# Routed chunks of a mixture-of-experts layer in two batches instead of three

**Trace summary.** How to read it: one execution, slowest core, us unless ns; L and a number is a source line. 1 busy time by engine, 2 the same in 40 slices (tenths; PEclk the granted TensorE clock), 3 DMA queues, 4 the chain that set the end, 5 groups by cost and what they waited for, 6 DMA issues and landing times.

```text
span 712.5 us, 13660 instructions
## 1 busy us (share of the span) xinstructions
PE 631.4 (89%) x3792; PEld 518.6 (73%) x3793; DVE 483.9 (68%) x1223; ACT 344.0 (48%) x673; POOL 462.5 (65%) x471
## 2 busy tenths in 40 slices
PE   2997867888967889999999998999999999999991
PEld 1665655665543469999999998999999976666650
DVE  5458885998742557676767676747366667969674
ACT  7497617763541125455555553555555535422521
POOL 6100007777776657777777777777777777777771
PEclk9999998999988999999999998999999999999996
DMA  7998994111111327777787786788888783311221
GB/s 238 418 430 226 358 402 187 52 45 52 52 52 41 108 81 209 225 218 228 224 226 222 220 222 187 208 230 227 228 229 228 203 240 121 97 52 52 73 59 46
DMA packets 141798, 128.49 MB, mean 180 GB/s; under 512 B 11542, under 2 KB 127086, under 8 KB 141294
## 3 DMA queue, kind: packets, MB, share of 16 engines
q1 hardware_dynamic: 127430, 98.73, 44.7%
q0 software_dynamic: 14336, 29.39, 13.8%
HBM read 56.77 MB, written 71.30 MB: 180 GB/s over the span
## 4 chain that ended last, share of the span: by engine, by line
PE 75%; DVE 15%; ACT 5%; issue 3%; DMA 1%; POOL 1%; DVEq 0%; ACTq 0%
PE GU L839 18%; PE OT L859 13%; PE XT L828 6%; PE HT L848 6%; PE GU L896 5%; PE GU L897 5%; PE XT L905 5%; PE GU L774 2%; PE OT L646 2%; PE GU L775 2%; DVE arena L1252 2%; PE GU L629 2%; PE GU L630 2%; PE MI L790 1%; ACT arena L940 1%
## 5 line engine op out<-in xcount | busy, mean ns | idle before, releaser
L544 POOL DMA_INDIRECT xs_dram<-x1r,slots x224 | 227.1, 1014 | 161.9 <-DVE slots L1354 84.4
L552 POOL DMA_INDIRECT arena<-os_dram,slots x224 | 220.6, 985 | 68.3 <-issue 56.7
L839 PE MATMUL GU<-wgu_sb,arena 128*128 x832 | 143.7, 316 | 0.3
L839 PEld LDWEIGHTS GU<-wgu_sb,arena 128*128 128x128 f32 x832 | 125.5, 192 | 1.6 <-issue 1.0
L1481 DVE TENSOR_TENSOR mlpw_sb<-GU,mlpw_sb 128x352 f32<-128x352 f32 x104 | 54.6, 525 | 103.2 <-ACT mlpw_sb L1093 90.9
L859 PE MATMUL OT<-wd_sb,arena 88*128 x832 | 112.2, 278 | 0.9 <-ACT ol L1103 0.9
L1103 ACT ACTIVATE ol<-OT 128x512 f32<-128x512 f32 x104 | 62.1, 597 | 98.6 <-PE OT L859 96.8
L859 PEld LDWEIGHTS OT<-wd_sb,arena 88*128 88x128 f32 x832 | 102.4, 194 | 2.2 <-issue 1.5
L1093 ACT ACTIVATE mlpw_sb<-GU 128x352 f32<-128x352 f32 x104 | 48.2, 463 | 57.9 <-PE GU L839 56.4
L1490 DVE COPY arena<-HT 88x512 f32<-88x512 f32 x104 | 70.4, 677 | 0.0
L1530 DVE SCALAR_TENSOR_TENSOR x_all<-arena,wk,x_all 128x128 f32<-128x128 f32 x224 | 63.3, 342 | 7.2 <-DMA arena<-os_dram,slots 7.2
(11 more groups left out here) (182 smaller groups left out, 896.2 us busy)
## 6 DMA issues: line engine op xcount, KB each, us to landing
arena<-xs_dram SPq DMA_DIRECT2D x104, 256.0 KB
os_dram<-ol SPq DMA_DIRECT2D x104, 256.0 KB, 2.5
xs_dram<-ol SPq DMA_DIRECT2D x8, 2048.0 KB, 25.7
xs_dram<-ol SPq DMA_DIRECT2D x4, 2560.0 KB, 17.7
wgu_sb<-wgu_dram SPq DMA_DIRECT2D x1, 5632.0 KB
xs_dram<-x1r,slots POOLq DMA_INDIRECT x224, 2.2
arena<-os_dram,slots POOLq DMA_INDIRECT x224, 2.8
wd_sb<-wd_dram SPq DMA_DIRECT2D x1, 2816.0 KB
```

The source lines that it names most:

```text
L544: g.indirect_dma_start(out=xs[b], out_offset=bass.IndirectOffsetOnAxis(ap=slots[:, c:c + 1], axis=0), in_=x1r[:, t, :], in_offset=None).th ...
L552: return g.indirect_dma_start(out=gbuf[:, c % 2, i, k, :], out_offset=None, in_=os[batch_of(c)], in_offset=bass.IndirectOffsetOnAxis(ap=sl ...
L839: ins = mm(GU[:, 2 * r + i // 2, (i % 2) * 2 * I:(i % 2 + 1) * 2 * I], xg[:, r, i * P:(i + 1) * P], wgu_sb[:, bass.ds(at[i], 2 * I)], star ...
```

**Old kernel.**

| what | value |
|---|---|
| median of 3 runs | 717.45 us (712.3 to 717.82) |
| the profiled execution | 714.34 us |
| its span in the profile | 712.5 us |
| TensorE (PE) busy | 631.4 us, 89% |
| VectorE (DVE) busy | 483.9 us, 68% |
| ScalarE (ACT) busy | 344.0 us, 48% |
| GpSimd (POOL) busy | 462.5 us, 65% |
| scatters (L544) | 224, busy 227.1 us, 2.2 us from issue to landing |
| gathers (L552) | 224, busy 220.6 us |
| store of a quad (`os_dram<-ol`) | 2.5 us from issue to landing |
| chain that ended last | PE 75%, DVE 15%, ACT 5%, issue 3% |

**Computes.**

```python
rw = _route(x, gate_w, gate_bias)          # (4096, 64), 8 experts of 64 per token
expert_out = jax.vmap(lambda gw_, uw_, dw_: _mlp(x, gw_, uw_, dw_))(Wg, Wu, Wd)   # I = 88
routed = jnp.einsum('eth,te->th', expert_out, rw)
shared = _mlp(x, Sg, Su, Sd)
out = (routed + shared).reshape(B, S, H)
...
x = _layernorm(x + ffn(x), axis=-1)
```

**Change tried.** Chunks 0 to 2 stay the first batch; chunks 3 to 6 become one batch in place of two. The tiles go from 160 + 128 + 128 = 416 to 160 + 192 = 352, the quads from 104 to 88. The sums of chunks 0 to 2 stand in the quads, those of chunks 3 and 4 in the dense steps, those of chunks 5 and 6 behind the dense steps; the roots for the final layer norm go from three to four groups. The table on GpSimd is rewritten for this order.

```diff
-BATCHES = (3, 2, 2)
+BATCHES = (3, 4)
...
-SUM_AT = (14, 17, 21, 24)
+SUM_AT = (14, 17, 20)
...
-SUMS_IN_DENSE = {8: 4, 22: 5, 36: 6}
-STATS_IN_DENSE = {0: 0, 1: 1, 2: 2, 3: 3, 16: 4, 30: 5, 43: 6}
-ROOT_AT = (5, 31)
+SUMS_IN_DENSE = {9: 3, 25: 4}
+STATS_IN_DENSE = {0: 0, 1: 1, 2: 2, 17: 3, 33: 4}
+ROOT_AT = (5, 35)
...
     for b in range(NBAT):
-        at = max(at, POOL_AT + STEP * FIRST[b + 1] * CT * K + 4.0)
+        if b == 0:
+            at = max(at, POOL_AT + STEP * FIRST[1] * CT * K + 4.0)
         for q in range(Q0[b], Q0[b + 1]):
+            if b + 1 < NBAT and q == Q0[b + 1] - 2:
+                at = max(at, POOL_AT + STEP * FIRST[b + 2] * CT * K + 4.0)
...
+def pool_time(n):
+
+    when = POOL_AT + STEP * n
+    second = SCATTERS + FIRST[1] * CT * K
+    if n >= second:
+        stored = POOL_AT + STEP * SCATTERS + 4.0 + 3.05 * (Q0[2] - Q0[1]) + 4.0
+        when += max(0.0, stored - POOL_AT - STEP * second)
+    return when
...
 def due(n):
 
-    done = [s for s in progress() if s[0] <= POOL_AT + STEP * n - SLACK]
+    done = [s for s in progress() if s[0] <= pool_time(n) - SLACK]
     return done[-1][1:]
...
-ROOTS = ((0, len(SUM_AT)), (len(SUM_AT), NS - 1), (NS - 1, NC))
+ROOTS = ((0, 3), (3, 5), (5, 6), (6, NC))
+ROOT_AFTER = (3, 5, 7, 8)
...
             def final_root(r):
                 lo, hi = ROOTS[r]
-                act.wait_ge(s_cmv, hi)
+                act.wait_ge(s_cmv, ROOT_AFTER[r])
...
-            final_root(2)
-            act.wait_ge(s_ncmean, 3)
-            for t in tiles(NS - 1):
-                final_norm(t, t % CT == CT - 1)
+            for r, c in ((2, NS - 2), (3, NS - 1)):
+                final_root(r)
+                act.wait_ge(s_ncmean, r + 1)
+                for t in tiles(c):
+                    final_norm(t, t % CT == CT - 1)
...
             mean_variance(tiles(NS))
-            inverse_deviation(2)
+            for r, c in ((2, NS - 2), (3, NS - 1)):
+                for k in range(K):
+                    add_round(c, k)
+                dve.wait_ge(s_acc, CT * K * (c + 1))
+                mean_variance(tiles(c))
+                inverse_deviation(r)
             normalize(tiles(NS))
```

**Outcome.** Change in run time: +4.8%.

With two batches the kernel takes 749.46 us (median of 10 runs, 746.74 to 750.76), where the kernel before, run beside it, takes 715.31 us. The ratio is 1.048, with a 95% interval of 1.0455 to 1.0506: slower by 4.8%. The profiled execution has a span of 748.5 us, against 712.5 us.

The account below looks back on a forecast made before the run. GpSimd and TensorE were to wait for each other at two hand-overs: last gathers from 574 us, the last starting at 738 us, plus 11 us tail and 1 us time over span, gave 750 us, between 741 and 758.

Parts of the forecast that it names:

- The wait of TensorE: Before quad 38: TensorE reaches it at 379 us, starts at 415 us after the last scatter, losing 36 of 49 us.
- The rest of TensorE's stage: After the wait: 50 quads take 153 us, some more at low clock, ending about 570 us.
- The start of the last 128 gathers: GpSimd, after the last quad's copy and store: these gathers issue from 574 us.
- The spacing of the gathers: GpSimd's gather queue: 1.29 us from gather to gather, so the last of 128 starts at 738 us.
- The tail: From the last gather's start to the span's end: 11 us, covering last additions, statistics and root.
- Time over span: Measured time beyond the profiled span: 1 us added, giving 750 us.
- The step that missed: GpSimd after the scatters: 96 first gathers end near 534 us, then nothing it may issue for 40 us.
- The other side: Late gathers, TensorE and VectorE quiet: 1.0 us each, 37 us cheaper, 713 us; within 1% had chance 0.03.

Follow-up runs that it names:

- the run with free loads: Changed kernel, but scatters of chunks 3 to 6 go to an unread buffer and the second batch loads zeros without waiting: 715.78 us, ratio 1.0018.
- The run that was to show it: Changed kernel with chunks 3 to 6 gathered from scattered input rows, and no GpSimd table waits behind those 128 gathers: 736.65 us, ratio 1.0318.

**Why the prediction was right.**

The main cause of the 4.8%: in the changed kernel the second half of TensorE's expert work waits for the last of all 224 scatters, and the last 128 gathers wait for the last of that work, so that two engines which ran side by side take turns. With the first of these waits taken away alone (the second batch loads a zero-filled buffer, all DMAs, quads, sums and roots kept) the kernel takes 715.78 us, 1.0018 of the kernel before, in place of 749.46 us. With the waits of GpSimd's table removed, and these two kept, it takes 741.32 us: the table has a share of 8.1 us, because it holds back the scatters that TensorE now waits for.

Point by point:

- **The wait of TensorE.** It was said that TensorE would reach quad 38, whose step in the software pipeline transposes the first tiles of the second batch, at 379 us, and would start it at 415 us, behind the last scatter. TensorE stopped at 377.4 us and started at 415.26 us, an idle stretch of 37.86 us. When GpSimd's table waits were removed, the last scatter moved from 410.13 to 400.63 us and quad 38's start with it, to 405.87 us: the wait hangs on the scatters' end.
- **The rest of TensorE's stage.** For the 50 quads left 153 us and "some more" at a low clock were forecast, to an end at 570 us. It took 156.6 us, to 571.8 us. After the idle stretch the first eight gate-and-up matmuls took 2.71 us, and those of the next quad 1.36 us, the ratio of 2.4 to 1.2 GHz; the mean granted clock was 0.69 from 415 to 425 us and 1.00 from 440 to 572 us. The Trainium skill, in "TensorE: Matmul & The Clock Gate", Part 1, has these two states of the clock, the lower one after idleness; the trace agrees, by the 2.71 and the 1.36 us.
- **The start of the last 128 gathers.** It was said that they start when the last quad's results are stored, at 574 us; they started at 575.75 us.
- **The spacing of the gathers.** 1.29 us each was used, the mean over all gathers of the kernel before. It was 1.275 us for the last 127 ((737.71 - 575.75) / 127), 2 us less in all. By luck this met the 2 us that the start was late: the last gather was forecast at 738 us and started at 737.71 us.
- **The tail.** 11 us were forecast from the last gather's start to the end of the span, 10.8 us were measured. The two chunks summed behind the dense steps cost nothing here, since their data comes one round every 5.0 us and VectorE adds a round in 1.14 us.
- **Time over span.** 1 us was added to the span. The profiled execution took 750.28 us with a span of 748.5 us, so 1.8 us; the median of the ten runs lies 0.8 us below that execution. That the forecast of 750 us is only 0.5 us off is in part luck, since these small misses cancel.
- **The step that missed.** It was said that GpSimd would issue the first 96 gathers straight behind the scatters, be through near 534 us, and then have one idle stretch of 40 us. It was through at 556.9 us, and had two idle stretches: 20.31 us before the first gather, since the last two quads of the first batch leave TensorE's pipeline only behind the second batch's first tiles, and 18.86 us before the 97th. The sum, 39.2 us, came out as said, and the end did not hang on the split: with the first of the two waits taken away (chunks 0 to 2 gathered from another buffer) the second grew to 41.94 us, and the kernel took 750.18 us.
- **The other side.** As the strongest way to an unchanged time it was said that late gathers might come every 1.0 us while TensorE and VectorE are quiet. That did not happen: after 688.74 us TensorE was done and VectorE busy for 1.14 us of every 5.0 us, and the spacing was still 1.26 us.

One thing the forecast did not say, though it stands in its own numbers: TensorE's saving could not have shortened this kernel by much even without the wait. In the run with free loads TensorE was done at 652.4 us, and the end still came at 712.0 us, behind the same 448 indirect DMAs of GpSimd, which had 6.65 us of idle time left between the 96th gather and the 97th. Taking out 16 quads shortened the engine that had a partner just as long.

Waiting for the last store cost 11.5 us of the loss when it was removed alone (the last four chunks gathered from the scattered rows: 737.98 us), less than its 18.86 us on the timeline, since another wait, 8.89 us long and released by a matmul of TensorE, came up behind it. That this one is GpSimd's table is read from the trace and the code: the table asks there for the 87th quad's gate-and-up products, which ended at 561.71 us, and the gather started at 561.98 us. The run that was to show it left that wait in place, and took 736.65 us.

**What to carry to other kernels.**

A batch is a barrier in both directions: merging two batches saves their padding, but the consumer's first load then waits for the merged producer's last row, and the way back again. Before a saving on one engine is counted, set the moments side by side: when would the consumer reach the merged batch, when is the producer through, and how much of the producer's work stands behind the consumer's last result (here 128 DMAs at 1.27 us, 162 us, which nothing could run ahead of). Idle time on a queue counts only if the next fixed moment moves with it: 20.3 us of it were worth nothing here, while 37.9 us on the other engine were worth 33.7 us.

**What the runs showed that was not expected.**

- The new order of sums alone, on the three batches of before, took 728.62 us, ratio 1.018 (1.014 to 1.0221), where a small gain was expected. VectorE began the last 64 sums at 697.97 us, with all their gathers issued, and needed 9.80 + 9.83 us for them. What decides is when the dense steps end. Here TensorE's last dense work began at 695.35 us and the last gather at 697.03 us, and the order cost 14 us. In the changed kernel TensorE was done 49 us before the last gather, and in the run with free loads, whose gathers came nearly as early as in the kernel before (the last at 701.24 us), also 49 us; in both the tail behind the last gather was 10.8 us.
- With the table's waits removed the scatters still came at 1.33 us each (295.7 us for 223), not at the 1.27 us of most rows: 42 last over 1.0 us, up to 1.44 us, where most last 0.97 us, and there was one gap of 3.09 us. So their end moved by 9.5 us and not by 20, and the kernel's time by 8.1 us (741.32 us). What lengthens these rows was not tried.
- In that same run TensorE's stage took 3.1 us longer than in the kernel after (159.5 against 156.4 us). 1.3 us of it lie behind one short wait for VectorE that both kernels have (2.35 and 2.36 us): the mean granted clock behind it was 0.57 over 4 us in that run and 1.00 in the kernel after. Another 1.0 us lies in the first quad after the long wait. Why the clock fell behind the short wait in one and not in the other is open.
